# A perceiver block: order of the slot stage's tail, of the queries' low parts, and place of four key rotations

**Profiler page.** The page is one execution under the profiler, slowest core; times in us unless marked ns, Lnnn a source line. Parts: engine busy times, 40 slices in busy tenths (PEclk is TensorE's granted clock), DMA queues, the critical chain, the costliest instruction groups (busy, mean ns, idle before and its releaser), DMA issues. The chain is left out here.

```text
span 443.0 us, 11250 instructions; the slowest of 8 cores (438.3 to 443.0 us)
## 1 busy us (share of the span) xinstructions
PE 395.8 (89%) x4389; PEld 294.1 (66%) x4389; DVE 278.3 (63%) x661; ACT 218.5 (49%) x608; POOL 150.7 (34%) x155
## 2 busy tenths in 40 slices
PE   1899899977999988978999999999999989779996
PEld 1554444345666666746777878888888776547984
DVE  3266867657896969652476776777777786615232
ACT  2353343336784847442446565556555564326431
POOL 1077687643000020000364474455455453120000
PEclk9999999985999999999999999999999999969999
DMA  7927100007600000002300050031003000000001
GB/s 192 273 93 249 36 3 1 0 7 234 222 3 1 1 0 3 1 0 80 136 1 4 28 188 3 4 122 55 4 2 127 4 1 4 0 1 1 1 0 47
DMA packets 6311, 23.62 MB, mean 53 GB/s; under 512 B 2175, under 2 KB 3892, under 8 KB 5236
## 3 DMA queue, kind: packets, MB, share of 16 engines
q1 hardware_dynamic: 5972, 22.84, 16.0%
q10 hardware_dynamic: 288, 0.08, 0.1%
HBM read 22.39 MB, written 0.52 MB: 52 GB/s over the span
## 5 line engine op out<-in xcount | busy, mean ns | idle before, releaser
L886 POOL TENSOR_TENSOR group_low<-staging,group_high 128x512 fp32r<-128x512 f32 (+1 forms) x18 | 33.4, 1868 | 36.1 <-ACT group_high L1235 36.1
L538 PE MATMUL a_weight_ps<-ident,a_weights 128*86 128x128 f32 x192 | 28.9, 290 | 5.1 <-DVE a_weights_t L669 5.1
L305 PE MATMUL q_big_ps<-q_q_full,staging 128*96 128x512 f32 x64 | 30.5, 599 | 2.9 <-ACT q_q_full L214 1.5
L391 DVE TENSOR_TENSOR q_straight<-q_big_ps,q_crossed 96x512 f32<-96x512 f32 x32 | 20.5, 679 | 19.5 <-POOL q_crossed L255 19.4
L594 ACT ACTIVATE a_weights<-a_score_ps,a_peak 128x257 f32<-128x257 f32 x64 | 29.5, 468 | 3.3 <-DVE a_peak L656 3.2
L71 PE MATMUL s_vg_ps<-group_low,rows_high 128*128 128x512 f32 x64 | 28.0, 438 | 1.7 <-ACT s_values L1215 1.7
L255 POOL TENSOR_TENSOR q_crossed<-q_crossed,sin_q 96x1024 f32<-96x1024 f32 x10 | 23.6, 2360 | 16.2 <-ACT q_crossed L224 16.2
L1341 DVE RECIPROCAL s_inv_z<-s_s_ps 128x256 f32<-128x256 f32 x16 | 28.0, 1748 | 0.0
L538 PEld LDWEIGHTS a_weight_ps<-ident,a_weights 128*86 128x86 f32 x192 | 20.4, 128 | 11.1 <-issue 9.1
L656 DVE TENSOR_REDUCE a_peak<-a_score_ps 128x2 f32<-128x514 f32 x32 | 21.9, 687 | 6.2 <-PE a_score_ps L527 6.2
L1152 ACT ACTIVATE s_prob<-s_ok 128x256 f32<-128x256 f32 x16 | 6.7, 417 | 38.5 <-DVE s_ok L1306 38.4
(11 more groups left out here) (276 smaller groups left out, 1145.8 us busy)
## 6 DMA issues: line engine op xcount, KB each, us to landing
staging<-in_slot_w SPq DMA_DIRECT2D x4, 2304.0 KB, 11.6
staging<-in_wq SPq DMA_DIRECT2D x4, 512.0 KB, 7.2
fold_w<-in_xwo_t SPq DMA_DIRECT2D x1, 2048.0 KB, 10.3
staging<-in_ffn_a SPq DMA_DIRECT2D x1, 1856.0 KB, 8.7
staging<-in_wkq SPq DMA_DIRECT2D x4, 384.0 KB, 7.8
staging<-in_ffn_b SPq DMA_DIRECT2D x1, 1344.0 KB, 7.5
staging<-in_ctx SPq DMA_DIRECT2D x2, 576.0 KB, 15.1
fold_w<-in_fold SPq DMA_DIRECT2D x1, 1024.0 KB, 11.7
```

The lines of the kernel that those rows point to most:

```text
L305: last = pe.matmul(big_ps[h % 2][0:QC, c, :], wkq_raw[k % 2][:, j, c * QC:(c + 1) * QC], q_full[h % 2][:, :], start=True, stop=True)
L538: last = pe.transpose(weight_ps[0:LN, e, c * P:(c + 1) * P], weights[u % NW][:, e, c * LN:(c + 1) * LN], ident[:, :])
L886: pool.tensor_tensor(low, part_of(staging[m % 2], part), high.bitcast(F32), ALU.subtract).then_inc(low_ready[part], 1)
```

**Old kernel.**

| | before |
|---|---|
| time, median of three runs | 445.38 us |
| profiled execution: its time, its span on the slowest core | 444.76 us, 443.0 us |
| busy: TensorE, VectorE, ScalarE, GpSimd | 395.8, 278.3, 218.5, 150.7 us |
| `make_queries`: last operation | 95.7 us |
| `attend`: first operation | 96.8 us |
| slot stage: last operation; experts: first product | 390.7 us; 391.9 us |
| granted clock of TensorE, 100 to 110 us and 390 to 400 us | 0.50 and 0.66 of full speed |

**Task.**

```python
# cross attention, 16 heads
q = apply_rope(einsum('bshk,hkq->bshq', x_norm @ Wq.T, w_kc_q))
keys = apply_rope(ctx)                     # rotated once for all heads
scores = (q @ W_qr) @ (keys @ W_kr).T
x += (softmax(scores) @ keys @ w_kc_kv) @ Wo.T
# slot attention: two scans over time with slots p = exp(s - z), softmax between,
# then a norm over each head, a gate, and the product with Wo
x += slot_attention(layernorm(x))
# experts
r = layernorm(x)
h = r @ down_w + down_b
out = sum_over_top_2(gate * (gelu(gelu(h * mask_e) @ w1_e + b1_e) @ w2_e + b2_e))
out += 0.1 * (gelu(gelu(h) @ shared_w1 + shared_b1) @ shared_w2 + shared_b2)
x += out @ up_w + up_b + gelu(r) @ core_w + core_b
```

**Patch.** In `make_queries` the low half of a pair's queries is taken at the start of the following step, and keys are rotated in every third step, four times; the remaining four rotations are made at the start of `attend`. The barrier after `make_queries` and the one ahead of `experts` go. In `attend` the table of Exp is loaded by a one-column activation ahead of the first unit, and the halved norm weight is made in step 5 and not ahead of the first. In the slot stage's tail the table of Gelu is loaded after the last Exp, rows for the final turn have two buffers, the heads of the last two units are turned and projected ahead of the final rows, and the `down_w` product, its gelu and its split are made there, tile by tile. `experts` begins with the hidden products of two chunks, and the router's logits and the last core product follow them.

```diff
-EARLY = 6
+EARLY = 4
+OWN = 12
...
-        keys_at = {t: t // 2 for t in range(0, 2 * EARLY, 2)}
+        keys_at = {3 * n: n for n in range(EARLY)}
...
             def step(t, at):
+                if at(-2) is not None and at(-2) % 2 == 1:
+                    low_queries(at(-2) // 2)
                 if at(1) is not None:
...
-                if at(-1) is not None and at(-1) % 2 == 1:
-                    a = at(-1) // 2
-                    dve.wait_ge(s["query_high_ready"], a + 1)
...
+                if at(-1) == H - 1:
+                    low_queries(NP - 1)
...
# attend
+            act.activation(to_load[:, :], minus_half[:, 0:1], ACT.Exp)
             act.wait_ge(s["padded"], 1)
...
-            dve.wait_ge(s["norm_loaded"], 16)
-            dve.tensor_scalar(half_norm[:, :], norm_w[:, :], 0.5, None, ALU.mult).then_inc(s["half_norm_ready"], 1)
-            dve.wait_ge(s["half_norm_ready"], 1)
...
+                if t == first_piece_at:
+                    dve.wait_ge(s["norm_loaded"], 16)
+                    dve.tensor_scalar(half_norm[:, :], norm_w[:, :], 0.5, None, ALU.mult).then_inc(s["half_norm_ready"], 1)
...
# slot_attention, tail on TensorE
             head_product(LAST)
-            mix(10, 14)
+            mix(10, 13)
             project(LAST - 2)
-            turn_final(0)
-            mix(14, NCH)
             pe.wait_ge(s["prob_t_ready"], units)
             turn_heads(LAST - 1)
-            core_product(0)
+            turn_final(0)
+            mix(13, NCH)
             pe.wait_ge(s["heads_low_ready"], LAST - 1)
             turn_heads(LAST)
+            project(LAST - 1)
+            down_product(0)
+            project(LAST)
             turn_final(1)
-            project(LAST - 1)
+            core_product(0)
+            turn_final(2)
+            down_product(1)
             core_product(1)
-            project(LAST)
-            turn_final(2)
+            turn_final(3)
+            down_product(2)
+            down_product(3)
             core_product(2)
-            turn_final(3)
...
# slot_attention, tail on ScalarE
             exp_prob(LAST)
+            act.activation(to_load[:, :], minus_half[:, 0:1], ACT.Gelu)
...
-            keep_final(0)
             keep_heads(LAST - 1)
             keep_heads(LAST)
-            for i in range(1, NT):
+            for i in range(NT):
                 keep_final(i)
+                gelu_down(i)
...
# experts, TensorE
-            for c in range(DC):
-                last = pe.matmul(h_ps[:, :], down_w[:, c, :], rows_t[:, c, :], start=c == 0, stop=c == DC - 1)
-            last.then_inc(s["h_done"], 1)
...
+            hide(0)
+            hide(1)
             for k in range(NT):
                 for c in range(DC):
                     last = pe.matmul(turn_ps[:, k * NE:(k + 1) * NE], rows_t[:, c, k * P:(k + 1) * P], t["router_w"][:, c, :], start=c == 0, stop=c == DC - 1)
             last.then_inc(s["logit_done"], 1)
-            pe.wait_ge(s["gelu_high_ready"], 1)
-            pe.wait_ge(s["gelu_low_ready"], 1)
...
# perceiver_block, after make_queries and ahead of experts
-                semaphores_end()
...
-        semaphores_end()
```

More of the change, by code:

```diff
@@ L131, in make_queries @@
         FA = NP // len(FOLD_AT)
-        own = range(1, 2 * EARLY, 2)
-        keys_at = {t: t // 2 for t in range(0, 2 * EARLY, 2)}
+        own = range(1, OWN, 2)
+        keys_at = {3 * n: n for n in range(EARLY)}
         def shared(h):
@@ L365, in _, with low_queries @@
             dve.wait_ge(rotation_loaded, 16 * len(rotation))
+            def low_queries(a):
+                dve.wait_ge(s["query_high_ready"], a + 1)
+                high, low = (half[:, :, a, :] for half in queries)
+                dve.tensor_tensor(low, query_ps[a % 2][:, :].rearrange("p (b s) -> p b s", s=S), high.bitcast(F32), ALU.subtract).then_inc(s["query_low_ready"], 1)
             def step(t, at):
+                if at(-2) is not None and at(-2) % 2 == 1:
+                    low_queries(at(-2) // 2)
                 if at(1) is not None:
@@ L376, in step @@
                     dve.tensor_tensor(big, big, over_batches(rotation["cos_q"][:, :, :]), ALU.mult).then_inc(s["straight_ready"], 1)
-                if at(-1) is not None and at(-1) % 2 == 1:
-                    a = at(-1) // 2
-                    dve.wait_ge(s["query_high_ready"], a + 1)
-                    high, low = (half[:, :, a, :] for half in queries)
-                    dve.tensor_tensor(low, query_ps[a % 2][:, :].rearrange("p (b s) -> p b s", s=S), high.bitcast(F32), ALU.subtract).then_inc(s["query_low_ready"], 1)
+                if at(-1) == H - 1:
+                    low_queries(NP - 1)
                 if at(1) is not None:
@@ L440, in attend @@
         rows = sb("rows", [P, D])
-        norm_w, half_norm = sb("norm_w", [DV, 1]), sb("half_norm", [DV, 1])
+        norm_w, half_norm, to_load = sb("norm_w", [DV, 1]), sb("half_norm", [DV, 1]), sb("to_load", [P, 1])
         context = [sb(f"context{n}", [P, NP, BT, S]) for n in range(2)]
@@ L656, in step @@
                     dve.tensor_reduce(peak[:, u % NW, :], score_ps[u % 2][:, :, 0:L], X, ALU.max, negate=True).then_inc(s["peak_ready"], 1)
+                if t == first_piece_at:
+                    dve.wait_ge(s["norm_loaded"], 16)
+                    dve.tensor_scalar(half_norm[:, :], norm_w[:, :], 0.5, None, ALU.mult).then_inc(s["half_norm_ready"], 1)
                 n = piece_at(t - 1)
                 if n is not None:
+                    if n * PIECE == wo_from:
+                        dve.wait_ge(s["half_norm_ready"], 1)
                     dve.wait_ge(s["piece_high_ready"], n + 1)
@@ L726, in part_of, with slot_attention @@
     return ap[:, at:at + chunks * columns].rearrange("p (c n) -> p c n", c=chunks)
-def slot_attention(nc, sem, w, x_sb, moments, rstd, minus_half, ident, mask, mask_s, rows_split, staging, split, w1_split, stats, e_sb, rows_t, gelu_x):
+def slot_attention(nc, sem, w, x_sb, moments, rstd, minus_half, ident, mask, mask_s, rows_split, staging, split, w1_split, stats, e_sb, rows_t, gelu_x, gelu_high, gelu_low):
     units = NT * NG
@@ L749, in slot_attention @@
         rows = sb("rows", [P, D])
+        final = [rows, sb("final", [P, D])]
         norm_w = sb("norm_w", [DV, 1])
@@ L752, in slot_attention @@
         qk = [[sb(f"{name}{n}", [P, 2, 2, P]) for n in range(2)] for name in ("q", "k")]
-        tanh, squares, heads = sb("tanh", [P, GV]), sb("squares", [P, GV]), sb("heads", [P, GV])
+        tanh, squares, heads, to_load = sb("tanh", [P, GV]), sb("squares", [P, GV]), sb("heads", [P, GV]), sb("to_load", [P, 1])
         first, second = sb("first", [P, 2, 2, S]), sb("second", [P, 2, 2, S])
@@ L769, in slot_attention @@
                  "stats_done", "eps_added", "moments_ready", "rstd_done", "new_rows_ready", "new_rows_turned", "rows_t_ready",
-                 "gelu_x_ready", "core_done", "core_added",
+                 "gelu_x_ready", "core_done", "core_added", "h_done", "gelu_h_ready", "gelu_high_ready",
                  "norm_loaded", "wo_scaled",
@@ L808, in slot_attention @@
         core_w = staging[0][:, FFN_COLUMNS[0]:FFN_COLUMNS[1]].rearrange("p (c n) -> p c n", c=DC)
+        gelu_h = tanh
+        down_w = staging[0][:, FFN_COLUMNS[1]:FFN_COLUMNS[2]].rearrange("p (c n) -> p c n", c=DC)
         core_ps = (pair_ps[:, 1, 0:D], vg_ps[:, 0:D], pair_ps[:, 1, 0:D])
@@ L898, in _ @@
             over_z(LAST)
+            root_of(LAST - 1)
             tile_root(0)
-            root_of(LAST - 1)
             root_of(LAST)
@@ L994, in turn_final @@
                 for c in range(DC):
-                    last = pe.transpose(final_rows[:, c * P:(c + 1) * P], rows[:, c * P:(c + 1) * P], ident[:, :])
+                    last = pe.transpose(final_rows[:, c * P:(c + 1) * P], final[i % 2][:, c * P:(c + 1) * P], ident[:, :])
                 last.then_inc(s["new_rows_turned"], 1)
@@ L1008, in core_product @@
                 last.then_inc(s["core_done"], 1)
+            def down_product(i):
+                pe.wait_ge(group_loaded[0], 32)
+                pe.wait_ge(s["rows_t_ready"], i + 1)
+                pe.wait_ge(s["heads_ready"], units)
+                until(pe, s["gelu_h_ready"], i)
+                for c in range(DC):
+                    last = pe.matmul(head_ps[:, i * P:(i + 1) * P], down_w[:, c, :], rows_t[:, c, i * P:(i + 1) * P], start=c == 0, stop=c == DC - 1)
+                last.then_inc(s["h_done"], 1)
             def second_product(u):
@@ L1241, in _ @@
             over_units(step)
+            def gelu_down(i):
+                mine = slice(i * P, (i + 1) * P)
+                act.wait_ge(s["h_done"], i + 1)
+                act.activation(gelu_h[:, mine], head_ps[:, mine], ACT.Gelu, bias=e_sb["down_b"][:, 0:1]).then_inc(s["gelu_h_ready"], 1)
+                act.wait_ge(s["gelu_h_ready"], i + 1)
+                act.activation(gelu_high[:, mine], gelu_h[:, mine], ACT.Copy).then_inc(s["gelu_high_ready"], 1)
```

(58 more changed lines are left out.)

**Outcome.** The edit saved 2.7% of the run time.

The changed kernel takes 433.25 us (median of four runs, 432.96 to 433.42) against 445.13 us for the kernel before in the same comparison: a ratio of 0.973, with a 95% interval of 0.9713 to 0.9747. The profiled execution took 433.17 us, with a span of 431.0 us on its slowest core (443.0 us before). Runs in which the cores of one die showed a lower granted clock than the others, and took some per cent longer, are left out of all medians of this document.

What follows compares the result with a forecast made beforehand. TensorE was taken to bound make_queries, and short waits of every engine in turn the start of attend. Terms 0.5 + 3 + 1.5 + 3.5 + 2 = 10.5 us, 9.9 after rotations, gave 435.5 us; range 431.5 to 440.

Steps and rivals of the forecast that it cites:

- query stage: In make_queries: TensorE bounds, busy 9.54 of 10 us, so lighter GpSimd work and later low parts bring 0.5 us.
- experts: From last turned rows to first hidden product: 9 us before; logits and core product still cost time after; net 2 us.
- tail: In the slot stage's tail: Gelu table load and projections moved ahead bring the last rows some 3.5 us earlier.
- start of attention: At attend's start: norm-weight wait 1.75 us, Exp load 1.28 us and a barrier leave the path, together 3 us.
- Barrier: At attend's start: one counted 0.5 us within the 3 us; another stands in the 9 us after the last rows.
- 1.5 us for the clock: In attend: less idle time may keep TensorE's clock up, worth some 3 us, of which half is counted.
- 0.6 us lost to the rotations: At attend's start: GpSimd's two more rotations, 3.3 us each, run beside VectorE; 9.9 of 10.5 us expected to remain.

**Why the prediction was right, and where its terms were off.**

The time was forecast at 435.5 us within 431.5 to 440, and 433.25 us was measured. The direction and the places were right. That the number came so near is in part luck: the query stage (0.5 us forecast, 2.9 measured) and the experts (2 and 5.3) were much too small, the tail (3.5 and 1.75) too large for the kernel as changed, and the start of attention was near (3.9 and 3.3) with its parts the wrong way round.

The main cause of the measured 12 us is the end of the kernel, from the slot stage's tail on, which takes 69.2 us and not 76.25 (medians over cores, from the first product of the mix). The largest part of it is the new order of the tail, with the Gelu table loaded early and two row buffers: 4.8 us, from 74.3 to 69.5 us between two kernels without the barrier ahead of the experts and with the down product left in the experts, which differ in the tail's order (and in the stages ahead of it); 3.3 us of it lie in the tail and 1.5 us in the experts. Which of the three parts of the new tail brought how much was not tried.

*Tail, forecast 3.5 us from the table load and the projections moved ahead.* The size fits. With the down product left in the experts the tail takes 20.2 us without the barrier, against 23.5 in the old order: 3.3 us. In the changed kernel 1.55 us of this go to the down products and gelus that now stand in the tail, so the last rows come only 1.75 us earlier: on core 7 ScalarE made the third tile's gelu while the last rows, turned at 379.6 us, waited until 380.74 for their copy.

*Experts, forecast 2 us net.* This term was mis-sized: 5.3 us were measured. Of these, 1.95 us came with the removal of the barrier, 1.5 with the tail's new order, which kept the clock up, and 1.85 with the move of the down product into the tail, which took 1.55 us more for it. The forecast counted the chain behind the last rows from rows in which TensorE had only half its clock (the down product 3.75 us), and did not count that the tail's order would keep the clock up there. With the down product put back in the experts, at full clock, it takes 1.95 us, and the first hidden product comes 5.6 us after the last rows and not 8.85, with barrier and clock gone from the path. The move of the down product, which the forecast held to be the gain, is worth 0.3 us: what it takes off this chain (3.1 us) it pays back in the tail (1.55 us) and in the logits and core product that now stand ahead of the first y product (2.4 us, from 1.7 to 4.1 us between the two products); 1.1 us come back later in the experts.

*Barrier, counted at 0.5 us at attention and left inside the experts' term.* In the old order the removal of the one ahead of the experts alone was worth 1.95 us at the end of the kernel, and half of that was clock: the clock still fell to half, but for a shorter time. In the new order it was worth 1.0 us. That the barrier's idle time alone let the clock fall is refuted: with the new order and the barrier put back, the down product still takes 1.95 us. What was seen to differ is how busy TensorE was in the last 5 us of the tail, on core 7: 2.54 us in the old order (2.75 without the barrier), after which the clock fell, and 4.75 us in the new one with the down product in the experts, after which it did not; in the changed kernel it was 3.69 us, and the clock did not fall. The barrier ahead of attention was not put back alone.

*Query stage, forecast 0.5 us because TensorE was busy 9.54 of 10 us.* This step failed. Of the seven stretches of 10 us from 20 to 90 us, four show 10.00, the one that was read 9.54, and two 8.78, and the stage gained 2.9 us. VectorE waited 19.4 us in all for GpSimd's crossed products, which started late behind key rotations. Part of this reached TensorE, which was idle for 4.5 us of the stage before and for 2.4 us after (medians over cores). With six early rotations put back alone, VectorE's wait is 19.1 us again, TensorE idle for 3.7 us and the stage 2.05 us longer; with the queries' low parts put back alone the stage is 0.55 us longer.

*Start of attention, forecast 3 us, with 1.5 us for the clock and 0.6 us lost to the rotations.* The stage gained 3.3 us, but not by these parts. The waits did leave the path: from the end of the query stage to the first weights 2.0 us pass on core 7, and 5.3 before. Yet between cores with the same time at half clock (13.7 us) attention is only about 0.8 us shorter, so that most of those 3.3 us is made up within the stage. The other 2.5 us come with the clock: the time at half clock in attention went from 13.7 us on seven of eight cores to 10.2 us or less on seven of eight. With the old start put back alone it is 13.7 us or more on all eight, and attention takes 107.1 us, as in the kernel before (107.15). One core of the changed kernel kept 13.7 us, and it is the slowest one, so the time itself gained only 1.2 us from attention. The cost of the two more rotations did not show: with them moved back attention took 104.3 us against 103.85.

The table loads took 1.28 us before and after. The early one for Gelu is off the path: after it ScalarE still waits 1.35 us for TensorE, until 363.20 us. Its next activation starts 0.02 us after the load's end (361.65). The Trainium skill, page "ScalarE: Activation LUTs", section "What ACT_TABLE_LOAD costs", gives 1283 ns for a load, which the trace agrees with, and 1380 ns of drain besides, which does not show in the gap after the load here.

The two more rotations beside attention do slow single operations of VectorE. The pair of scalings by the inverse sum took, before, without GpSimd at work,

```profile
104.34 0.62 DVE L681 TENSOR_SCALAR a_weights<-a_weights,a_inverse 128x257 f32<-128x257 f32 x2
```

and after, first while GpSimd rotates keys and then as its last rotation ends (106.5 us):

```profile
95.93 1.50 DVE L690 TENSOR_SCALAR a_weights<-a_weights,a_inverse 128x257 f32<-128x257 f32 x2
...
106.43 0.62 DVE L690 TENSOR_SCALAR a_weights<-a_weights,a_inverse 128x257 f32<-128x257 f32 x2
```

The pairs between these two took 0.70, 1.17 and 1.49 us, and the one beside a rotation in the kernel before 1.36 us. The Trainium skill, page "Advanced Engine Details and Errata", section "VectorE Performance Modes", says that VectorE's second port is shared with GpSimd, so that GpSimd's instructions and those of VectorE in a two-port mode block each other. The 0.88 us more for the pair agree with that, but no run here shows that the port is the cause.

**What to carry to other kernels.**

Before work is moved off the last chain of a stage, order that stage's tail so that the engine that bounds the next stage idles as little as possible: here the order brought 4.8 us and the moved work 0.3 us. Durations read from a stretch at half clock are not what the work costs at full clock (3.75 and 1.95 us for the same product here); ask what the engine did ahead of the fall. For an engine that seems full, read several stretches and the helper engines' longest waits, not one stretch. And where the clock falls, compare cores with the same time at half clock before a gain is put down to the code.

**What the hardware showed that was not expected.**

The clock of TensorE falls to half on some cores and not on others of one execution: with the new tail and the barrier it fell inside the tail on four cores of eight, whose tail took 1.1 us more for it, and on the other four it did not. In the same trace it stayed up over the barrier, where TensorE was idle for 1.74 us in a row. What distinguishes these cases was not tried out. With the down products in the tail no core fell there: in the four traces of such kernels the tail took 21.7 to 21.8 us on all 32 cores, and in the changed kernel the end agreed within 0.2 us on all eight. At the start of attention, too, the cores of one execution of the changed kernel were at half clock for 3.4 to 13.7 us under the same code, and took 103.4 to 106.3 us with it.
